# Two projection banks, longer rings, and normalisation moved to ScalarE in a decoder layer

### Which function is being tuned?

```python
x = x + attn(layernorm(x), Wq, Wk, Wv, Wo)          # rope, causal softmax, 16 heads
x = x + ssm(ctx_1024, layernorm(x), ...)            # second argument is the gate z
x = x + moe(layernorm(x), gate_w, w1, w2, ...)      # top 6 of 16, plus shared expert

def step(state, xs):                                # inside ssm, over 512 positions
    d_t, B_t, C_t, u_t = xs
    dA = jnp.exp(d_t[..., None] * A)
    state = state * dA + (d_t * u_t)[..., None] * B_t[:, None, :]
    return state, jnp.einsum('ben,bn->be', state, C_t)
```

### What was edited?

The fills alternate between two banks, F[0] and F[1], each with its own semaphores. The second one is the old OB; the attention output of 128 queries now goes to the first columns of the transposes' bank TB and is copied out by ScalarE after each such block. Projections (q, k, v, wo) are issued in two halves, one ahead of the step's transposes and one behind. The layernorm's subtract and multiply leaves VectorE and becomes an activation with scale and shift on ScalarE (for the gate it is folded into the Silu). The rings of dBu, scan results and hC get one more buffer each (paid for by halving delta and du), the loads of B and the product dBu go two steps ahead and hC two steps behind the scan, and most entries of the engines' step lists move by one or two steps. The core of the diff:

```diff
@@ -41,9 +41,9 @@
 LAST = NB * NG * STEPS
 QR = 3
 BR = 3
-RU = 2
-RD = 3
-RH = 3
+RU = 3
+RD = 4
+RH = 4
 RP = 3
 RT = 5
 
...
@@ -161,8 +161,8 @@
         cacc = sb("cacc", [P, NE, S])
         ln3T = cacc
         u = sb("u", [P, NE, S])
-        delta = sb("delta", [P, NE, S])
-        du = sb("du", [P, NE, S])
+        delta = sb("delta", [P, 2, S])
+        du = sb("du", [P, 2, S])
         xdbl = sb("xdbl", [DR + 2 * DS, S])
...
@@ -211,7 +212,8 @@
         rhi = sb("rhi", [P, NT, TOPK], mybir.dt.int32)
         tokf = sb("tokf", [P, NT])
 
-        Y, F, TB, OB = bank[0], bank[1], bank[6], bank[7]
+        Y, TB = bank[0], bank[6]
+        F = [bank[1], bank[7]]
         SC = bank[2:4]
         DA = bank[4:6]
...
@@ -318,10 +325,10 @@
 
                 for b, g, s in steps():
                     n = number(b, g, s)
-                    if 0 <= n + 1 < LAST:
-                        load_b(n + 1)
-                    if 0 <= n - 1 < LAST:
-                        load_c(n - 1)
+                    if 0 <= n + 2 < LAST:
+                        load_b(n + 2)
+                    if 0 <= n - 2 < LAST:
+                        load_c(n - 2)
...
@@ -394,21 +401,27 @@
 
                 for b, g, s in steps():
                     n = number(b, g, s)
-                    if 0 <= n - 1 < LAST:
-                        c_product(n - 1)
-                    if 0 <= n + 1 < LAST:
-                        scan_input(n + 1)
-                    if (g, s) in ((0, 10), (1, 9), (2, 5)) and 0 <= b < NB:
+                    if 0 <= n - 2 < LAST:
+                        c_product(n - 2)
+                    if 0 <= n + 2 < LAST:
+                        scan_input(n + 2)
+                    if (g, s) in ((0, 11), (1, 11), (2, 7)) and 0 <= b < NB:
...
@@ -455,11 +468,12 @@
                         act.wait_ge(s_pv, (n - RT) // HG + 1)
                     act.activation(probT[:, n % RT, 0:w], TB[:, 0:w], ACT.Copy).then_inc(s_pt, 1)
 
-                def keep_attention(i):
-                    act.wait_ge(s_pv, (i + 1) * NT)
-                    if i >= NG:
+                def keep_attention(q):
+                    i, t = divmod(q, NT)
+                    act.wait_ge(s_pv, q + 1)
+                    if t == 0 and i >= NG:
                         filled(act, "wo", i // NG - 1, NT - 1)
-                    act.activation(ao[:, i % NG, :], OB[:, :], ACT.Copy).then_inc(s_ob, 1)
+                    act.activation(ao[:, i % NG, t * P:(t + 1) * P], TB[:, 0:P], ACT.Copy).then_inc(s_ob, 1)
 
                 def keep_states(i):
                     act.wait_ge(s_sum, (i + 1) * STEPS)
...
                 def gates(b):
 
-                    act.wait_ge(s_ln[1], (b + 1) * NT)
+                    if b >= 1:
+                        filled(act, "ln3", b - 1, NK - 1)
+                        act.wait_ge(s_xnst, 16 * b)
+                    act.wait_ge(s_scale[1], b + 1)
                     for t in range(NT):
-                        act.activation(ln[:, t, :], ln[:, t, :], ACT.Silu).then_inc(s_gate, 1)
+                        act.activation(ln[:, t, :], xb[:, t, :], ACT.Silu, bias=shift[:, 1, t:t + 1],
+                                       scale=rstd[:, 1, t:t + 1]).then_inc(s_gate, 1)
                     act.preload_act_table_set(PRE)
+
+                def normalize(kind, b, dst, src):
+                    act.wait_ge(s_scale[kind], b + 1)
+                    for t in range(NT):
+                        act.activation(dst[:, t, :], src[:, t, :], ACT.Identity, bias=shift[:, kind, t:t + 1],
+                                       scale=rstd[:, kind, t:t + 1]).then_inc(s_ln[kind], 1)
 
                 def inputs(b):
 
...
                     old, nxt = b - 1, b + 1
                     has_old, has_own, has_nxt = 0 <= old < NB, 0 <= b < NB, 0 <= nxt < NB
                     if s == 2 and 1 <= n // STEPS <= NB * NG:
-                        keep_attention(n // STEPS - 1)
-                    if s == 3 and 1 <= n // STEPS <= NB * NG:
                         keep_states(n // STEPS - 1)
+                    if 0 <= n - 3 < LAST:
+                        copy_probT(n - 3)
                     if 0 <= n + 1 < LAST:
                         decay(n + 1)
-                    if 0 <= n - 2 < LAST:
-                        copy_probT(n - 2)
-                    if n % 2 == 0 and 0 <= n < LAST:
+                    if n % HG == HG - 1 and 0 <= n - HG - 3 < LAST:
...
@@ -640,12 +673,9 @@
                         mark(v.tensor_scalar(nt3[:, kind, :], nt2[:, kind, :], -0.5, 1.5, ALU.mult, ALU.add))
                         settle()
                         mark(v.tensor_tensor(rstd[:, kind, :], r0[:, kind, :], nt3[:, kind, :], ALU.mult))
-
-                def normalize(kind, dst, src):
-                    settle()
-                    for t in range(NT):
-                        v.tensor_scalar(dst[:, t, :], src[:, t, :], mv[:, kind, t, 0:1], rstd[:, kind, t:t + 1], ALU.subtract,
-                                        ALU.mult).then_inc(s_ln[kind], 1)
+                        settle()
+                        v.scalar_tensor_tensor(shift[:, kind, :], mv[:, kind, :, 0], -1.0, rstd[:, kind, :], ALU.mult,
+                                               ALU.mult).then_inc(s_scale[kind], 1)
 
...
@@ -934,6 +966,8 @@
                     pe.wait_ge(s_prob, n + 1)
                     if n > 0:
                         pe.wait_ge(s_pt, n)
+                    if n % HG == 1 and n > HG:
+                        pe.wait_ge(s_ob, n // HG)
                     for k in range(n % STEPS // HG + 1):
                         ins = pe.transpose(TB[:, k * P:(k + 1) * P], prob[:, n % RP, k * P:(k + 1) * P], ident)
                     ins.then_inc(s_tp, 1)
@@ -941,14 +975,12 @@
                 def values(q):
 
                     i, t = divmod(q, NT)
-                    pe.wait_ge(s_pt, q * HG + HG)
+                    pe.wait_ge(s_pt, min(q * HG + HG + 1, LAST))
                     if t == 0:
                         drained(pe, "v", i // NG, i % NG)
-                        if i >= 1:
-                            pe.wait_ge(s_ob, i)
                     for k in range(t + 1):
                         for j in range(HG):
-                            ins = pe.matmul(OB[j * HD:(j + 1) * HD, t * P:(t + 1) * P], vg[:, i % QR, k, j * HD:(j + 1) * HD],
+                            ins = pe.matmul(TB[j * HD:(j + 1) * HD, 0:P], vg[:, i % QR, k, j * HD:(j + 1) * HD],
                                             probT[:, (q * HG + j) % RT, k * P:(k + 1) * P], start=(k == 0), stop=(k == t),
                                             skip_group_check=True)
                     ins.then_inc(s_pv, 1)
...
-                def project(b, g, c):
+                def project(f, b, g, c, half):
                     i = b * NG + g
-                    if c == 0:
+                    ins = None
+                    if c == 0 and half == 0:
                         drained(pe, "ln1", b, NK - 1)
                         pe.wait_ge(s_wqkv[i % 2], 16 * (i // 2) + 16)
                     if c < 2:
+                        for k in (2 * half, 2 * half + 1):
+                            ins = pe.matmul(f[:, :], wqkv[:, i % 2, c, k, :], lnT[:, k, :], start=(k == 0), stop=(k == NK - 1))
+                        return ins
+                    for t in (2 * half, 2 * half + 1):
                         for k in range(NK):
-                            ins = pe.matmul(F[:, :], wqkv[:, i % 2, c, k, :], lnT[:, k, :], start=(k == 0), stop=(k == NK - 1))
-                        return ins
-                    for t in range(NT):
-                        for k in range(NK):
-                            ins = pe.matmul(F[:, t * P:(t + 1) * P], lnT[:, k, t * P:(t + 1) * P], wqkv[:, i % 2, 2, k, :],
+                            ins = pe.matmul(f[:, t * P:(t + 1) * P], lnT[:, k, t * P:(t + 1) * P], wqkv[:, i % 2, 2, k, :],
                                             start=(k == 0), stop=(k == NK - 1))
                     return ins
 
...
-                def turn_by(b, g, c):
+                def turn_by(f, b, g, c):
                     if b * NG + g >= QR:
                         pe.wait_ge(s_sc, (b * NG + g - QR + 1) * STEPS)
                     pe.wait_ge(s_turn, (b * NG + g) * 2 + c + 1)
-                    pe.matmul(F[:, :], rot, turn[:, 0, :], start=True, stop=False)
-                    return pe.matmul(F[:, :], ident, turn[:, 1, :], start=False, stop=True)
-
...
-                def output(b, t):
+                def output(f, b, t, half):
                     drained(pe, "norm", b, NG - 1)
-                    for g in range(NG):
-                        ins = pe.matmul(F[:, :], ao[:, g, t * P:(t + 1) * P], wo[:, g, :], start=(g == 0), stop=(g == NG - 1))
+                    for g in (2 * half, 2 * half + 1):
+                        ins = pe.matmul(f[:, :], ao[:, g, t * P:(t + 1) * P], wo[:, g, :], start=(g == 0), stop=(g == NG - 1))
                     return ins
 
...
```

(124 more changed lines are left out.)

294 lines of the change are left out of this document (146 added, 148 removed).

### What did one profiled run look like?

The page is one execution under the profiler, slowest core; times in us unless marked ns, Lnnn a source line. Parts: engine busy times, 40 slices in busy tenths (PEclk is TensorE's granted clock), DMA queues, the critical chain, the costliest instruction groups (busy, mean ns, idle before and its releaser), DMA issues. The chain is left out here.

```text
span 2250.8 us, 37400 instructions
## 1 busy us (share of the span) xinstructions
PE 1940.8 (86%) x12520; PEld 1510.6 (67%) x12521; DVE 1161.1 (52%) x1905; ACT 912.3 (41%) x2053; POOL 1255.7 (56%) x1177
## 2 busy tenths in 40 slices
PE   4788888878888678887763989999999999999998
PEld 1355454554545545455532889999999999999997
DVE  3157757776667766676653324344444444444442
ACT  1245454553635436454521323233334333343332
POOL 0187666765678656787854555444444444444443
PEclk9978899978989789896775999999999999999999
DMA  3255445453444534434513445455555555555543
GB/s 116 67 183 183 148 147 183 132 175 127 146 164 134 167 122 149 142 115 159 194 41 117 112 66 130 78 115 115 113 113 113 151 117 110 121 129 136 116 81 57
DMA packets 128797, 286.10 MB, mean 127 GB/s; under 512 B 18128, under 2 KB 18256, under 8 KB 125152
## 3 DMA queue, kind: packets, MB, share of 16 engines
q1 hardware_dynamic: 93120, 208.04, 28.1%
q0 software_dynamic: 35568, 76.70, 18.6%
HBM read 238.18 MB, written 47.84 MB: 127 GB/s over the span
## 5 line engine op out<-in xcount | busy, mean ns | idle before, releaser
L379 POOL TENSOR_TENSOR hC<-hst,cn 128x512 f32<-128x512 f32 x256 | 330.4, 1291 | 242.2 <-DVE hst L620 204.8
L620 DVE TENSOR_TENSOR_SCAN hst<-bank,dBu 128x512 f32<-128x512 f32 x256 | 309.7, 1213 | 85.8 <-ACT bank L438 46.1
L372 POOL TENSOR_TENSOR dBu<-du,bn 128x512 f32<-128x512 f32 x256 | 330.8, 1292 | 6.9 <-DVE du L714 6.9
L1440 PE MATMUL bank<-xh,w1h 128*128 128x256 f32 (+1 forms) x1728 | 276.0, 282 | 6.0 <-issue 6.0
L1440 PE MATMUL bank<-xl,w1h 128*128 128x256 f32 (+1 forms) x1728 | 276.1, 282 | 0.0
L1388 DVE TENSOR_TENSOR a<-bank,silu 128x256 f32<-128x256 f32 (+1 forms) x216 | 91.3, 422 | 357.9 <-ACT silu L1313 357.9
L1440 PE MATMUL bank<-xh,w1l 128*128 128x256 f32 (+1 forms) x1728 | 275.2, 281 | 0.0
L1255 POOL DMA_INDIRECT out<-y,gone x142 | 228.6, 1610 | 56.3 <-issue 41.9
L1440 PEld LDWEIGHTS bank<-xh,w1h 128*128 128x128 f32 (+1 forms) x1728 | 234.9, 181 | 14.7 <-issue 10.0
L1440 PEld LDWEIGHTS bank<-xh,w1l 128*128 128x128 f32 (+1 forms) x1728 | 231.9, 180 | 0.0
L1440 PEld LDWEIGHTS bank<-xl,w1h 128*128 128x128 f32 (+1 forms) x1728 | 231.3, 180 | 0.0
(11 more groups left out here) (166 smaller groups left out, 3272.0 us busy)
## 6 DMA issues: line engine op xcount, KB each, us to landing
bn<-bc_scratch SPq DMA_DIRECT2D x256, 256.0 KB, 3.4
cn<-bc_scratch SPq DMA_DIRECT2D x256, 256.0 KB, 3.8
raw<-in_w SPq DMA_DIRECT2D x18, 1408.0 KB
wqkv<-in_wqkv SPq DMA_DIRECT2D x16, 768.0 KB, 6.5
raw<-in_w SPq DMA_DIRECT2D x18, 512.0 KB
xa<-in_x SPq DMA_DIRECT2D x4, 1024.0 KB, 8.1
xb<-in_x SPq DMA_DIRECT2D x4, 1024.0 KB, 7.0
out<-xb SPq DMA_DIRECT2D x4, 1024.0 KB, 6.1
```

Source lines behind the costliest of these rows:

```text
L372: pool.tensor_tensor(dBu[:, n % RU, :], du[:, e, :], bn[:, n % BR, :], ALU.mult).then_inc(s_dBu, 1)
L379: pool.tensor_tensor(hC[:, n % RH, :], hst[:, n % RD, :], cn[:, n % BR, :], ALU.mult).then_inc(s_hC, 1)
L620: v.tensor_tensor_scan(hst[:, n % RD, :], DA[n % 2][:, :], dBu[:, n % RU, :], 0.0, ALU.mult, ALU.add).then_inc(s_scan, 1)
L1440: ins = pe.matmul(dst, wp[par][:, k, off + o:off + o + m], xp[:, k, :], start=(i == 0), stop=(i == 3 * NK - 1))
```

### How fast was the old version?

| | before |
|---|---|
| median of 3 runs (lowest to highest), us | 2256.8 (2249.96 to 2259.05) |
| profiled execution, us | 2252.52 |
| its span in the profile, us | 2250.8 |
| TensorE matmul busy | 1940.8 us, 86% |
| GpSimd busy | 1255.7 us, 56% |
| VectorE busy | 1161.1 us, 52% |
| ScalarE busy | 912.3 us, 41% |
| mean granted TensorE clock | 0.913 |

### Did it help?

The kernel now needs 4.9% less time.

The changed kernel takes 2144.86 us (median of 4 runs, 2141.82 to 2146.55) against 2256.52 us (4 runs): ratio 0.9508, 95% interval 0.9485 to 0.9531. It is faster by 4.9%, 111 us by the ratio.

The account below looks back on a forecast made before the run. Mixer phase bound by chains between in-order queues, TensorE closest to its limit; a little under half its 179 us idle time returns, 0.32 us a step over 256 steps: 2257 - 80 = 2177 us, range 2105 to 2252.

Parts of the forecast that it names:

- The mixer phase is bound by chains between in-order queues: Mixer phase: no engine is full, TensorE closest at 107 to 108 of 130 us; expert phase stays as it is.
- The sum: Mixer phase: a little under half of TensorE's idle time returns, 0.32 us a step, 80 us, giving 2177 us.
- TensorE's own work is not cut: Mixer phase: overlap can return at most TensorE's idle time, 0.70 us a step, 179 us over 256 steps.
- the three long waits: Mixer phase: transposes' copy waits 227 us for TensorE, hC 153 for the scan, rope 62 for a projection; each is loosened.
- Normalisations leave VectorE: Mixer phase: 32 normalisations, mostly 0.54 us but up to 5.1, come off VectorE, little of it on the path.
- It adds little: Mixer phase: shorter, more frequent attention output copies, and transposes waiting for that copy every fourth step, cost little.
- the ring that the prediction named as the way to a slower kernel: Shared bank: transposes, copy, values, output copy stall TensorE 64 times by 1.5 us, no gain: 2353 us; slower overall 0.16.

### Why was the prediction right, and where it was not?

The main cause of the measured 111 us is the second projection bank together with the new order of the queues: with these two alone (short rings, whole projections and VectorE's normalisation put back) the kernel takes 2148.2 us where the kernel before, run beside it, takes 2249.5: ratio 0.9550, 102 of the 111 us. Neither does it alone. The second bank in the kernel before, in the old order and with the attention output sharing the transposes' bank, gives 2237.0 us, 18 us gained, and all of the change but the second bank gives 2288.8 us, 34 us lost (22 with the attention output in a bank of its own again).

*The mixer phase is bound by chains between in-order queues, not by an engine, and the expert phase stays.* Right. One scan took 1.21 us before and after, and a step went from 4.05 to 3.75 us with the same work. From the last scan's start to the end it is 1109.2 us before and 1106.5 after.

*The sum: 0.32 us a step from TensorE's idle time, 80 us in all, so 2177 us.* The scan stretch gave 75.7 us (1032.6 to 956.9), close to it. The step that failed is that the start has no term. The first scan begins 32.3 us earlier (109.0 to 76.7 us), which is about the 32 us between 2177 and the measured 2144.9. Before the first scan the projections run in a row with nothing beside them, and with one bank each waited for the reader of the last: 3.25 us behind each convolution, 0.69 us behind each copy. With one bank put back the first scan is at 108.8 us again; with the second bank alone in the kernel before it is at 75.3. So the start is the bank's alone. Half of the 32.3 us is matmul time: from TensorE's first fill to its last before the scans it was busy 61.8 us before (17.06 to 107.60 us) and 46.3 after (18.34 to 75.30), the rest is waiting. The granted clock of these stretches is 0.94 and 1.00, by which an estimate gives about 4 of these 15.5 us.

*TensorE's own work is not cut, so its idle time is the most that can come back.* The 179 us of idle time were not used up, but the premise missed: idle time in the scan stretch fell by 49.1 us (185.1 to 136.0), and TensorE's busy time, which the prediction held fixed, by 26.6 (847.6 to 820.9). So it is in part luck that 75.7 us came so near the forecast 80: that was a choice of a little under half of the idle time, with no row for the share, and idle time alone gave 49.1. The matmuls are all but the same (5146 and 5112 in the stretch), their mean time is lower: 619 ns instead of 672 for one matmul of the query and key projections. The granted clock of the stretch does not settle why, 0.86 before and 0.87 after: with all fills put back into one bank it is 0.87 too, and the same 5112 matmuls are busy 847.4 us. With the second bank alone in the kernel before TensorE is busy 848.9 us, at 0.85. So this part, too, came only with bank and order together, and why the matmuls are shorter stays open.

*The change loosens each of the three long waits.* The waits fell, but their length was no guide to their worth. ScalarE's wait in front of the copy of the transposes looked largest, 227 us in 780 and 291.7 us over the 256 scans, and fell to 107.2. With ScalarE's old order put back it is long again, 344.9 us, and the kernel loses only 18 us. With TensorE's old order put back, scores at the head of even steps and fills ahead of the sum of the states, it loses 58 us: the row maxima then wait 264.8 us instead of 142.6 over the 256 scans. The prediction did not name the move of the scores. What it did name is worth less: with hC one step behind the scan again and the rings short again the kernel loses 9 us, and with projections issued whole 5, which the intervals don't tell from nothing.

*Normalisations leave VectorE, little of it on the path.* Right: with the normalisations put back on VectorE the kernel loses 5 us, which the intervals don't tell from nothing.

*It adds little: a wait of the transposes for the copy of the attention output.* Right in the new order, where TensorE waits 26.4 us for it in 957 us; there, with a single fill bank, a bank of its own for the output took 12 us off. In the old order it is the ring that the prediction named as the way to a slower kernel: with the second bank alone in the kernel before TensorE waits 90.7 us there, and the scan stretch is 20.6 us longer than before. What a second bank would give in the old order without that ring, no run shows.

What stays open: of the order, TensorE's part (58 us) and ScalarE's part (18 us) were taken back singly (the scores together with the sum of the states); the lists that move a fill's reader one step later, and the skip term whose wait of 28.0 us went to zero, were only moved with everything else. That the late reader is what makes one bank so bad in the new order (45.2 us of waits in front of the projections instead of 23.0) is read from the trace and was not tried by itself.

### What carries over to other kernels?

A second buffer between a producer and its reader pays where the order of the queues lets the producer run ahead, so change both and test them both ways: here the bank alone gave 18 us, everything else without it lost 22 to 34, and the pair gave 102. Rank waits by taking them back, not by their length: ScalarE's wait for the transposes, 227 us in 780 us of the trace before, came back with ScalarE's old order and cost 18 us; TensorE's old order, with which a much shorter wait grew, that of the row maxima for the scores (62 us in the same 780), cost 58. And give the start of a pipeline its own term: with one buffer it is a chain of producer and reader with nothing to hide it, and here it was three tenths of the gain.

### What did the runs show of the hardware?

A copy on VectorE of 128x512 elements, 0.43 us at its shortest, took up to 8.34 us in the kernel after. VectorE and GpSimd in order of time there (start us, us):

```profile
878.64 8.34 DVE L687 COPY rrep<-rinv 128x512 f32<-128x512 f32 x1
```

```profile
878.28 1.00 POOL L124 DMA_INDIRECT slots_scratch<-entry,slot  x1 [0.17 <-issue]
879.32 1.27 POOL L386 TENSOR_TENSOR hC<-hst,cn 128x512 f32<-128x512 f32 x1
880.54 1.27 POOL L379 TENSOR_TENSOR dBu<-du,bn 128x512 f32<-128x512 f32 x1
881.77 1.25 POOL L400 TENSOR_TENSOR xb<-xb,yT 128x512 f32<-128x512 f32 x1
882.99 1.25 POOL L386 TENSOR_TENSOR hC<-hst,cn 128x512 f32<-128x512 f32 x1
884.21 1.25 POOL L379 TENSOR_TENSOR dBu<-du,bn 128x512 f32<-128x512 f32 x1
885.43 1.26 POOL L386 TENSOR_TENSOR hC<-hst,cn 128x512 f32<-128x512 f32 x1
```

The copy is shown from 878.64 us and ends at 886.98, just after GpSimd's unbroken row of products ends (885.43 + 1.26 = 886.69 us). So by the times it was held while GpSimd had one instruction behind the other. Alone it would have ended at about 879.07 us, before the first of the products began; up to there GpSimd was issuing an indirect DMA (878.28 to 879.28 us), and whether that held the copy the rows don't say. The Trainium skill, in SBUF — State Buffer, section "Who interferes with whom", says that a VectorE copy in its two-port form and a GpSimd instruction exclude each other and that the one that comes second waits in full. The trace agrees that one of the two stands still, though it doesn't show which form the copy took; and it shows that the wait can last not over one GpSimd instruction but over six in a row, 8.34 us. The normalisations that took up to 5.1 us on VectorE before are of the same look, but no run took GpSimd's work away beside them.

The four matmuls of an input projection at the start took 3.78 us each time before the change (one time behind a pause of 0.69 us, three times behind 3.25 us), and 1.98 us in the changed kernel behind pauses of 1.54 and 1.09 us. The granted clock is recorded as 1.00 in both stretches (24.24 to 52.39 us before, 21.91 to 34.57 after), the higher of its two levels, so these rows don't put the difference to the clock. The Trainium skill, in TensorE: Matmul & The Clock Gate, section "What's actually happening", says that the array's clock is throttled by default and that activity releases it; a factor of 1.9 fits that rule, and no clock row here shows it.
